# A first stage in two passes, with three tiles' neighbour sums in the second, and an output residual added by GpSimd

### What is the reference?

```python
xn = layernorm(x)                                    # x: 1250 x 512
h = layernorm(xn) * gamma + beta                     # graph layer
mean = segment_sum(h[src], dst) / max(count, 1)      # 21250 edges, sorted by dst
gnn = relu(mean @ W_l.T + b_l + h @ W_r.T) + xn
q, k, v = relu(xn @ Wq.T), relu(xn @ Wk.T), xn @ Wv.T     # linear attention, 16 heads of 32
vk = einsum("nhc,nhd->hcd", [v, 1], k)               # sums over all nodes
mix = (q . vk)[:-1] / ((q . vk)[-1] + 1e-15) @ proj.T + proj_bias
x1 = x + gnn + mix
out = x1 + expert_layer(layernorm(x1))               # product keys: queries, scores, top 16, 512 experts
```

### What was edited?

The first stage becomes two loops. The first loop does the norms, the transposes, W_l and W_r, and keeps the transposed inputs of all ten tiles in SBUF; R's results go out through two buffers. The chunks' windows are computed ahead of the first tile. The second loop does v, k, queries and their sums, and after each tile but the first one third of a tile's neighbour sum, for tiles 0 to 2. The expert layer's weights are loaded one by one and centered one by one; projection and denominators of tiles 0 to 2 move behind the second loop. The output's identity product is taken out, and GpSimd adds x1 to the result in SBUF.

```diff
 # TensorE
+            for i in range(NT):                        # first pass
+                u = i % 2
+                pe.wait_ge(hT_ready, i * 4 + 4)
+                if i >= 2:
+                    pe.wait_ge(p_out, i - 1)
+                product(2 + 2 * u, hT[:, i, :, :], WlT, p_ps)
+                if i + 1 < NT:
+                    transposes(i + 1)
+                if i >= 2:
+                    pe.wait_ge(r_out, i - 1)
+                product(3 + 2 * u, hT[:, i, :, :], WrT, r_ps)
...
+            for i in range(NT):                        # second pass
+                product(2, xnT[:, i, :, :], WvT, v_ps)
+                product(4, xnT[:, i, :, :], WkT, k_ps)
...
+                if i:
+                    (sum_first, sum_second, sum_rest)[(i - 1) % 3]((i - 1) // 3, 1, 0)
...
             def output(p):
                 pe.wait_ge(G_ready, p + 2)
                 for j in range(4):
-                    nc.tensor.matmul(ps[0:T, 5, :], GT[:, j, :], up[:, j, :], start=(j == 0), stop=False)
-                nc.tensor.matmul(ps[0:T, 5, :], ident[0:T, 0:T], x1[:, ds(p % 3, 1), :].rearrange("p a d -> p (a d)"),
-                                 start=False, stop=True).then_inc(out_ps, 1)
+                    last = nc.tensor.matmul(ps[0:T, 5, :], GT[:, j, :], up[:, j, :], start=(j == 0), stop=(j == 3))
+                last.then_inc(out_ps, 1)
 
             def prologue():
+                pe.wait_ge(attn_ready, 2)
+                denominators(0, 6)
...
+                for g in range(4):
+                    last = nc.tensor.matmul(ps[:, 2 + g, :], Mb[:, g, :], projT[:, g, :], start=True, stop=True)
+                last.then_inc(mixed_ps, 1)
                 pe.wait_ge(mixed_ready, 1)
-                for m in range(3):
-                    if m:
-                        pe.wait_ge(agg_out, m + 1)
-                    open_columns()
-                    sum_first(m, False)
-                    sum_second(m)
-                    if m:
-                        project(m - 1, 4)
-                    sum_rest(m)
-                    denominators(m, 5)
+                pe.wait_ge(agg_out, 4)
+                project(0)
+                denominators(1, 5)
...
                 transpose_y(0)
                 head(0)
-                pe.wait_ge(Wq_centered, 2)
+                project(1)
+                denominators(2, 5)
+                pe.wait_ge(Wq_centered, 4)
+                pe.wait_ge(ffn_loaded[4], 16)
                 body(0, None, None, None)
 # SyncE, behind the second pass
+            for i in range(NT):
+                sp.wait_ge(q_out, i + 1)
+                sp.dma_start(q_kept[i, :, :], qb[i % 2]).then_inc(q_spilled[i % 2], 16)
+                if i in (4, 7):
+                    load_rows((i - 1) // 3)
+            sp.wait_ge(qry_ps, NT)
+            for g in (3, 4):
+                sp.dma_start(wbig[:, g, :, :], w_ffn[:, g, :, :]).then_inc(ffn_loaded[g], 16)
+            for u in range(2):
+                sp.wait_ge(q_spilled[u], 16 * (NT // 2))
+            load_queries(0)
 # GpSimd
+            def add_residual(p):
+                pool.wait_ge(res_ready, p + 2)
+                nc.gpsimd.tensor_tensor(res[:, :], res[:, :], x1[:, p % 3, :], ALU.add).then_inc(sum_ready, 1)
 # VectorE, in the loop
-                        dve.wait_ge(out_ps, p + 1)
+                        dve.wait_ge(sum_ready, p + 1)
                     sum_up(n2, need, done)
```

More of the change, by code:

```diff
@@ L216, in build @@
         FROM_ONE = [
[L217 to L220, removed]
+            qh_ready, G_ready, v2_ready, stored, res_ready, mean_out, x1_ready, nrm_ps, pin_ready, agg_out, proj_out,
+            s_ps, sc_ready, vT_ready,
         ]
@@ L251, in _, with load_x @@
-            sp.dma_start(dst_f, dst_rows.rearrange("c (h t) -> c h t", h=2)).then_inc(edges_loaded, 16)
-            sp.dma_start(xs[:, 2:NT, :], x[2 * T:N, :].rearrange("(t p) d -> p t d", p=T)).then_inc(x_loaded, 16)
+            def load_x(lo, hi, counter):
+                for a, b in ((0, 112), (112, T)):
+                    sp.dma_start(xs[a:b, lo:hi, :], x[lo * T:hi * T, :].rearrange("(t p) d -> p t d", p=T)[a:b, :, :])\
+                        .then_inc(counter, 16)
+            load_x(0, 1, x0_loaded)
@@ new lines, in load_rows, with load_queries @@
+            def load_rows(m):
+                sp.wait_ge(mean_out, m + 1)
+                sp.dma_start(Rm, R_kept[ds(m * T, T), :]).then_inc(rx_loaded, 16)
+                sp.dma_start(xm, x_kept[ds(m * T, T), :]).then_inc(rx_loaded, 16)
+            def load_queries(m):
+                sp.wait_ge(pin_ready, m + 1)
+                sp.dma_start(qm.rearrange("p g t -> p (g t)"), q_kept[ds(m, 1), :, :].rearrange("a p w -> p (a w)"))\
+                    .then_inc(q_loaded, 16)
+            for g in range(2):
+                sp.dma_start(wbig[:, g, :, :], w_ffn[:, g, :, :]).then_inc(ffn_loaded[g], 16)
@@ L257, in _ @@
+            for u in range(2):
+                sp.wait_ge(R_spilled[u], 16 * (NT // 2))
+            sp.wait_ge(x_spilled, 16 * NT)
+            load_rows(0)
             sp.wait_ge(bq_split, 1)
@@ new lines, in _ @@
+            sp.wait_ge(qry_ps, NT)
+            for g in (3, 4):
+                sp.dma_start(wbig[:, g, :, :], w_ffn[:, g, :, :]).then_inc(ffn_loaded[g], 16)
+            for u in range(2):
+                sp.wait_ge(q_spilled[u], 16 * (NT // 2))
+            load_queries(0)
+            sp.dma_start(up[:, :, :], e_up[0:512, :].rearrange("(j p) d -> p j d", p=128)).then_inc(up_loaded, 16)
+            load_queries(1)
+            load_rows(3)
+            load_queries(2)
+            load_queries(3)
@@ L284, in store_tile @@
             def store_tile(p):
-                sp.wait_ge(res_ready, p + 2)
+                sp.wait_ge(sum_ready, p + 1)
                 sp.dma_start(out[ds(p * T, T), :], res[:, :]).then_inc(stored, 16)
[L288 to L295, removed]
+            for i in range(1, NT - 3):
+                load_rows(i + 3)
+                load_queries(i + 3)
@@ L334, in _, with inverse_deviation1 @@
             pool.wait_ge(small_loaded, 16 * 3)
[L336 to L340, removed]
+            def inverse_deviation1(t, u):
+                pool.wait_ge(var1_ready, t * 2 + (u + 1))
+                rsqrt(rs[:, u:u + 1], rstd1_ready)
+            inverse_deviation1(0, 0)
+            for t in range(NT):
+                inverse_deviation1(t, 1)
+                pool.wait_ge(xn_ready, t + 1)
                 pool.sem_inc(sums_open, 1)
-                nc.gpsimd.tensor_tensor(xs[:, ds(i, 1), :], xs[:, ds(i, 1), :], xn.unsqueeze(1), ALU.add)\
-                    .then_inc(pad_ready, 1)
-                pool.wait_ge(pad_ready, i + 1)
+                nc.gpsimd.tensor_tensor(xs[:, t, :], xs[:, t, :], xn, ALU.add).then_inc(pad_ready, 1)
+                if t + 1 < NT:
+                    inverse_deviation1(t + 1, 0)
+                pool.wait_ge(pad_ready, t + 1)
                 pool.sem_inc(sums_open, 1)
[L346 to L354, removed]
+                nc.gpsimd.tensor_tensor(xs[:, t, :], xs[:, t, :], pb_bc, ALU.add).then_inc(xs_ready, 1)
             pool.wait_ge(ecol_loaded, 32)
-            pool.wait_ge(bq_ready, 48)
             pool.wait_ge(pads_ready, 1)
+            pool.wait_ge(bounds_ready, 1)
             for u in range(2):
-                pool.wait_ge(plane_stored[u], 16 * (NT // 2) + 1)
-            pool.wait_ge(bounds_ready, 1)
+                pool.wait_ge(plane_stored[u], 16 * (NT // 2))
             def bounds_of(m):
@@ L458, in iteration @@
                     squares(n, 1)
+                if p is not None:
+                    add_residual(p)
+                if n is not None:
                     stats(n, 3)
@@ new lines, in _ @@
+            act.wait_ge(xs_ready, NT)
+            for i in range(NT):
+                u = i % 2
+                if i in (4, 7):
+                    sums_out_first((i - 4) // 3)
+                act.wait_ge(kv_done, i)
+                act.wait_ge(v_ps, i + 1)
+                nc.scalar.activation(vS, ps[0:T, 2, :], ACT.Copy).then_inc(v_out, 1)
+                act.wait_ge(k_ps, i + 1)
+                nc.scalar.activation(kS, ps[0:T, 4, :], ACT.Relu).then_inc(k_out, 1)
+                act.wait_ge(qry_ps, i + 1)
+                if i >= 2:
+                    act.wait_ge(q_spilled[u], 16 * (i // 2))
+                nc.scalar.activation(qb[u], ps[:, 3, 0:4 * T], ACT.Relu).then_inc(q_out, 1)
@@ L629, in prologue @@
             def prologue():
-                for m in range(3):
-                    if m:
-                        projection_out(m - 1, 4)
-                    sums_out(m)
-                    denominators_out(m, 5)
+                denominators_out(0, 6)
+                act.wait_ge(mixed_ps, 1)
+                nc.scalar.activation(projT[:, :, :], ps[:, 2:6, :], ACT.Copy).then_inc(mixed_ready, 1)
+                projection_out(0)
+                denominators_out(1, 5)
```

(244 more changed lines are left out.)

365 lines of the change are left out of this document (112 added, 253 removed).

### What does the profiler show before the change?

The page is one execution under the profiler, slowest core; times in us unless marked ns, Lnnn a source line. Parts: engine busy times, 40 slices in busy tenths (PEclk is TensorE's granted clock), DMA queues, the critical chain, the costliest instruction groups (busy, mean ns, idle before and its releaser), DMA issues.

```text
span 1127.4 us, 15880 instructions
## 1 busy us (share of the span) xinstructions
PE 933.8 (83%) x4698; PEld 582.7 (52%) x4725; DVE 777.6 (69%) x2683; ACT 313.7 (28%) x633; POOL 415.1 (37%) x481
## 2 busy tenths in 40 slices
PE   3999999946667898997988989979889899793606
PEld 1556566521223645654665556556656566563405
DVE  3544333130283847898997987989979889989891
ACT  1121122100002453135242251252422515424020
POOL 4022112025565153445466355454563522312000
PEclk9989999977889998699798897998988889786656
DMA  7522121176766023322333343223333400000000
GB/s 242 158 82 72 41 72 51 56 282 216 231 213 219 1 74 95 112 94 84 112 118 121 105 124 112 94 85 112 118 118 101 132 1 10 1 10 1 10 0 10
DMA packets 29962, 109.66 MB, mean 97 GB/s; under 512 B 4003, under 2 KB 7447, under 8 KB 28479
## 3 DMA queue, kind: packets, MB, share of 16 engines
q0 software_dynamic: 14400, 70.79, 20.0%
q1 hardware_dynamic: 14539, 37.18, 10.1%
q10 hardware_dynamic: 948, 0.79, 0.3%
HBM read 94.65 MB, written 14.08 MB: 96 GB/s over the span
## 4 chain that ended last, share of the span: by engine, by line
PE 59%; issue 13%; DMA 9%; POOL 8%; DVE 5%; ACT 4%; POOLq 2%; SPq 0%; DVEq 0%; ACTq 0%
PE ps L1242 13%; PE ps L1337 10%; PE ps L1111 10%; DMA arena<-planes,islot 7%; POOL arena L375 5%; PE ps L1277 4%; PE ps L1222 4%; PE ps L1194 3%; PE ps L1345 3%; PE ps L1136 3%; PE ps L1286 1%; POOL side L423 1%; DMA arena<-in_x 1%; PE ps L1143 1%; PE ps L1266 1%
## 5 line engine op out<-in xcount | busy, mean ns | idle before, releaser
L375 POOL DMA_INDIRECT arena<-planes,islot x180 | 213.0, 1183 | 83.7 <-issue 49.0
L1242 PE MATMUL ps<-wbig,xnT 128*125 128x512 f32 x320 | 152.9, 622 | 5.4 <-ACT xnT L537 5.4
L1194 PE MATMUL ps<-arena 128*128 128x512 bf16 x513 | 140.3, 407 | 2.7 <-issue 1.2
L1337 PE MATMUL ps<-arena 128*128 128x16 f16 (+1 forms) x1260 | 118.6, 243 | 18.2 <-issue 10.3
L1337 PEld LDWEIGHTS ps<-arena 128*128 128x128 f16 x1260 | 118.3, 231 | 23.5 <-issue 15.3
L1277 PE MATMUL ps<-knT,side 128*125 128x256 f32 x320 | 90.5, 433 | 28.9 <-ACT side L558 28.9
L1242 PEld LDWEIGHTS ps<-wbig,xnT 128*125 128x125 f32 x320 | 61.5, 198 | 78.0 <-issue 69.8
L332 POOL TENSOR_TENSOR rs<-rs,minus_half 125x2 f32<-125x2 f32 (+1 forms) x60 | 44.9, 749 | 133.8 <-DVE rs L702 111.9
L1277 PEld LDWEIGHTS ps<-knT,side 128*125 128x125 f32 x320 | 66.6, 214 | 47.6 <-ACT side L558 31.2
L411 POOL TENSOR_TENSOR side<-side 128x500 f32<-128x500 f32 x40 | 42.5, 1062 | 123.7 <-ACT side L558 123.1
L568 ACT ACTIVATE arena<-ps 125x512 f32<-125x512 f32 x80 | 46.9, 598 | 112.9 <-PE ps L1277 112.9
(11 more groups left out here) (215 smaller groups left out, 1624.0 us busy)
## 6 DMA issues: line engine op xcount, KB each, us to landing
wbig<-in_w_first SPq DMA_DIRECT2D x5, 1024.0 KB, 15.2
wbig<-in_w_ffn SPq DMA_DIRECT2D x5, 1024.0 KB, 13.6
planes<-arena SPq DMA_DIRECT2D x10, 375.0 KB
arena<-planes,islot POOLq DMA_INDIRECT x180, 4.8
R_kept<-arena SPq DMA_DIRECT2D x10, 250.0 KB
x_kept<-arena SPq DMA_DIRECT2D x10, 250.0 KB
q_kept<-arena SPq DMA_DIRECT2D x10, 250.0 KB
arena<-q_kept SPq DMA_DIRECT2D x10, 250.0 KB, 5.5
```

The costliest lines, as they stand in the source:

```text
L375: nc.gpsimd.indirect_dma_start(rows[:, u, :], None, planes[:, :], bass.IndirectOffsetOnAxis(ap=islot[:, s, u:u + 1], axis=0)).then_inc(row ...
L1194: last = nc.tensor.matmul(ps[:, 7, :], d_ap, rows[:, u, D * j:D * j + D], start=False, stop=False, skip_group_check=True)
L1242: nc.tensor.matmul(ps[0:T, j % 2, :], yT[:, k, :], WqT[:, j, k, :], start=(k == 0), stop=False)
L1337: last = nc.tensor.matmul(ps[:, 5 + q // 32, 16 * (q % 32):16 * (q % 32) + 8 * a], Lh_flat[:, q::64], Hh[:, part, :, 0:a, q].rearrange("p ...
```

### How fast was the old version?

| | |
|---|---|
| time, median of 3 | 1127.88 us (1127.37 to 1130.52) |
| profiled execution | 1129.19 us, span 1127.4 us |
| TensorE busy | 933.8 us, 83% |
| VectorE busy | 777.6 us, 69% |
| ScalarE busy | 313.7 us, 28% |
| GpSimd busy | 415.1 us, 37% |
| mean granted TensorE clock | 0.868 of full |
| chain that ended last, by engine | PE 59%, issue 13%, DMA 9%, GpSimd 8%, VectorE 5%, ScalarE 4% |

### What happened to the run time?

The edit saved 5.0% of the run time.

The changed kernel takes 1071.89 us, the median of four runs (1067.94 to 1078.36), against 1129.02 us for the kernel before (1127.37 to 1130.52). The ratio is 0.950, with a 95% interval of 0.945 to 0.955: 57 us faster. The profiled execution took 1071.09 us, its span is 1069.3 us.

The account below looks back on a forecast made before the run. It took TensorE's gapless matmuls to bound the first stage and gathers the first three tiles' sums. From 1128 us: minus 34 before tile 0's queries, plus 6 back, minus 3 identity product, plus 1 addition: 1098 us, range 1080 to 1116.

Parts of the forecast that it names:

- The first pass goes at TensorE's pace, 8 us per tile: First pass: two products and the transposes per tile, some 8 us; VectorE's work, some 7 us, just fits.
- a chain of four engines at 13 us per tile: First pass waits on VectorE, GpSimd, TensorE, ScalarE: +50 us, giving 1148 us; strongest way to slower, slower overall given 0.04.
- It ends near 118 us: First pass's end: start near 29 us, a few us lost on the weights, end near 118 us.
- The second pass takes 122 us and the sums' 53: Second pass: 12.2 us per tile, 122 us in all, plus 53 us for three tiles' sums; ends near 295 us.
- The gathers hide, one group per tile: Second pass: gathers for the first three tiles' sums, one group per tile, hide under the pass.
- 24 us until tile 0's queries: After the second pass: reload behind 2 MB of weights, denominators, reciprocal, projection, norm, transposes, 24 us until tile 0's queries.
- Together 34 us gained there: Up to tile 0's queries: they start at 320 us instead of 354, 34 us gained.
- 6 us go back: Behind tile 0's queries: one projection, one set of denominators and VectorE's attention work of tiles 1 and 2 cost some 6 us.
- The identity product is worth 3 us, GpSimd's addition costs 1: Output: 0.6 us per tile leaves TensorE, half of ten reach the end, 3 us; GpSimd's addition costs 1 us, last tile.

### Why was the prediction right about the direction and missed the size?

The main cause of the 57 us is what the change hides. In the kernel before, the neighbour sums of the first three tiles stood alone, and TensorE waited for gathers: 120 us passed between the end of the first stage and the end of those sums. In the changed kernel the same sums stand between the products of v, k and queries, and TensorE waits for none of the gathers. With the sums put behind the second pass, and all else as changed, the kernel took 1122.9 us instead of 1071.9: 51 of the 57 us come from the interleaving. The same nine groups of sums took 95 us there and 39 us in the changed kernel, and 5 of these 56 us went back on a longer way to tile 0's queries. The rest of the change gives about 5 us net.

The prediction named this mechanism, and forecast 1098 us with a range from 1080. Two terms of its sum failed, by 14 us each: the end of the first pass, and the price of the sums in the second. Either one put right would have brought the forecast's lower bound below the measured time. Point by point:

- **The first pass goes at TensorE's pace, 8 us per tile.** Right: 7.72 us per tile, busy for 76.6 of 78.0 us. Its fear, a chain of four engines at 13 us per tile, did not come.
- **It ends near 118 us.** 14 us too late. The pass starts at 22.96 us where 29 were taken, a number that was the edge of a chosen window and no instruction's start. Another 3 us are the tile's 7.72 us, taken as 8, ten times. The rest is the time lost on the weights: 9 us were left for it, and 81 us for a pass of ten tiles at 7.72 us leave 4.
- **The second pass takes 122 us and the sums' 53.** The first number held: with the sums moved behind it, the pass took 122.6 us. The second failed. The pass with its sums took 162 us (104.98 to 266.90), so the sums cost 39 us. The 53 us had been taken from records in a stretch where TensorE waited for gathers and was granted a clock of 0.75 to 0.87. Such records price a product at 0.31 to 0.32 us. With two of three products left out of these sums the second pass took 138.7 us, 0.216 us less for each of the 108 products. This term was 14 us too large.
- **The gathers hide, one group per tile.** Right: six pieces need some 10.6 us where nothing covers them, a tile of the second pass lasts 16.7 us.
- **24 us until tile 0's queries.** It was 287.75 - 266.90 = 20.9 us, nearly on the chain that was named. One link was missing: the projection waited for ScalarE's copy of the product of the attention sums and the projection weights, which ended at 278.5 us, after the reciprocal and the product behind it on VectorE (276.7). The last long wait, 3.3 us, is for the norm of tile 0 on VectorE.
- **Together 34 us gained there.** It was 66.4 us: 14 from the first pass, 14 from the second with a us between them, 4 from the way behind it.
- **6 us go back.** Between tile 0's queries and the first expert weights 66.4 - 62.9 = 3.5 us went back, with the projection and denominators of tiles 1 and 2 in that stretch, so the step held in kind and was 2.5 us too large. From the first expert weights to the last another 3.2 us went (643.7 us, against 640.5), and behind those 1.5 us; both are of the size by which single traces differ, and no cause was found.
- **The identity product is worth 3 us, GpSimd's addition costs 1.** No gain was seen from the swap. With the product put back and GpSimd's addition taken out the kernel took 1070.35 us against 1071.89, well inside either kernel's spread. The prediction read the product as 0.6 us per tile, which is one of its two instructions: it had 1.02 us per tile, 10.2 us in all. Half of it was taken to reach the end, on TensorE's high busy share alone, in a loop with a period of some 75 us. Whether the product's time was off the path, or was eaten up by the addition or by the lower granted clock (0.85 against 0.88 in 200 us of the loop), was not separated. In the last tile GpSimd's addition (1.26 us) and the missing product (1.02 us) nearly cancel.

The terms ahead of tile 0's queries were all taken too long, by 32 us in sum, so nothing among them cancelled; a range of plus and minus 18 us has no room for that. Behind the queries 8 us went back where the sum had 4, which brought the forecast 4 us nearer to the measured time, and that was luck.

The rival explanation, that the early loads of the expert weights brought the gain, was tried in the kernel before: with the five 1 MB loads beside the gathers cut to 64 KB it took 1118.7 us, 9.6 us less. That is too little for the 57 us. It need not add to the 51 us, as the changed kernel hides the gathers whatever delays them; this is argued and not shown. How the net 5 us split between the two passes, the earlier start of the gathers and the earlier centering was not tried.

### What carries over to other kernels?

Put a stretch that waits for memory between stretches that TensorE fills by itself, and count the gain as the wait plus what the lower clock cost in it, less the work that the wait used to hide and that is now bare (5 us here). Price the work that moves by its records where nothing waits, as matmuls read in a starved stretch are dearer than they will be. Move work off an engine with a high busy share only after asking which wait ends last in that loop: ten products with 10.2 us of TensorE's time, traded for ten additions on GpSimd, gave nothing here.

### What did the runs show of the hardware that was not expected?

- The same sums ran at a granted clock of 0.78 when they stood alone, with waits of 3.7 to 4.7 us ahead of six of the nine groups, and of 1.00 between the products of the second pass. Three products after a wait of 4.65 us took 1.44 us, at a granted clock of 0.50, and 0.81 us a few us later, at 1.00.
- A TensorE that is busy for 99.6% of 162 us kept its full clock through all of it. In the loop, where it is busy for 189.3 of 200 us, the changed kernel was granted 0.85. The kernel before was granted 0.88 in the same part of the loop (187.0 of 200 us busy):

```profile
460.00:660.00 200.00, 186.97 (x1046) 122.67 (x1053) 178.37 (x681) 67.48 (x144) 98.65 (x115) 0.88 0.35 109
```

- In the kernel with the sums behind the second pass, all DMA moved 248 GB/s over the 95 us of the sums. The 48 gathers of 128 rows of 3 KB in that time make some 198 GB/s of that, an estimate from their bytes; the rest are other loads, two of 1 MB with expert weights among them. A group of six took 10.6 us there.
